# Decayed attention scores kept in their PSUM bank, with later decay products and a later fourth weight piece

## The edit

`Cm` is dropped: the decayed scores are written back into the PSUM bank that held the log decays, and `Ch` and `Cl` are taken from there. The log decays of a chunk are therefore computed one slot later, once `Cl` of the chunk before has been read out of the bank. The fourth weight piece moves from slot -1 to slot 0 and all later pieces shift with it, so that slot 29 has one too. In the start-up, POOL handles piece 2 before the first value remainder and waits for three more gate steps first, the scores of chunk 0 come before the gate transposes, one fill of `mx` is earlier, and the load of piece 3 is issued before the load of `EB`.

```diff
-        Cm = [[late(f"Cm{w}{g}", [P, 512]) for g in range(2)] for w in range(2)]
...
+            mx_act(act, 2 * HG - 1)
             act.wait_ge(g_col, 1)
...
         def g_pe_all(pe):
+            pe.wait_ge(b_uz, 1)
+            b_s_pe(pe, 0)
             pe.wait_ge(g_act, 7)
...
-            pe.wait_ge(b_uz, 1)
-            b_s_pe(pe, 0)
             pe.wait_ge(s_sel, 2 * HG)
             b_dl_pe(pe, 0)
...
-        for t in range(-1, NT):
-            if t not in (13, 29, 30, 31) and len(PIECE) + NAHEAD < NT:
+        for t in range(NT):
+            if t not in (13, 30, 31) and len(PIECE) + NAHEAD < NT:
                 PIECE[t] = len(PIECE) + NAHEAD
...
             for g in range(2):
-                ge(pe, b_D, 2 * t + g - 1)
+                ge(pe, b_Cl, 2 * t + g - 1)
                 dl = bank[:, g, :]
...
-                nc.scalar.copy(Ch[2 * (t % 2) + g][:, :], Cm[t % 2][g][:, :]).then_inc(b_Ch, 1)
+                nc.scalar.copy(Ch[2 * (t % 2) + g][:, :], bank[:, g, :]).then_inc(b_Ch, 1)
...
-                ge(dve, b_Ch, 2 * t + g - 3)
-                ge(dve, b_Cl, 2 * t + g - 3)
...
-                nc.vector.scalar_tensor_tensor(by4(Cm[t % 2][g][:, :]), bank[:, 4:8, g * P:(g + 1) * P], SCALE,
+                nc.vector.scalar_tensor_tensor(by4(bank[:, g, :]), bank[:, 4:8, g * P:(g + 1) * P], SCALE,
                                                by4(Dm[t % 2][g][:, :]), ALU.mult, ALU.mult).then_inc(b_C, 1)
...
-                nc.vector.tensor_tensor(Cl[k][:, :], Cm[t % 2][g][:, :], Ch[k][:, :], ALU.subtract).then_inc(b_Cl, 1)
+                nc.vector.tensor_tensor(Cl[k][:, :], bank[:, g, :], Ch[k][:, :], ALU.subtract).then_inc(b_Cl, 1)
...
-                ge(pe, b_D, 2 * NT)
+                ge(pe, b_Cl, 2 * NT)
...
-            if 1 <= t + 3 < NT:
-                b_dl_pe(pe, t + 3)
+            if 1 <= t + 2 < NT:
+                b_dl_pe(pe, t + 2)
...
+            w_sync(sp, 3)
             b_e_sync(sp, 0)
-            for n in range(3, NAHEAD + 2):
-                w_sync(sp, n)
...
-            mx_act(act, 2 * HG - 1)
             w_store(act, 1)
...
-            pool.wait_ge(g_dve, 10)
+            pool.wait_ge(g_dve, 14)
             w_pool(pool, 1)
+            w_pool(pool, 2)
             b_v_pool(pool, 0)
             pool.wait_ge(g_cols, 2)
             b_kw_pool(pool, 0)
-            w_pool(pool, 2)
```

## The computation

```python
log_D = where(tril, cs[:, :, None] - cs[:, None, :], -inf) + ig[:, None, :]
max_log_D = max(log_D, axis=-1, keepdims=True)
D_mat = exp(log_D - max_log_D)
C = einsum('hsd,htd->hst', qh, kh) / sqrt(DH) * D_mat
normalizer = maximum(abs(C.sum(-1, keepdims=True)), exp(-max_log_D))
h = einsum('hst,htd->hsd', C / (normalizer + EPS), vh)
x = x + tanh(g_xattn) * layernorm(h) * ln_scale
...
scores = sigmoid(layernorm(x) @ gate.T + bias); top_scores, selected = top_k(scores, 2)
for e in range(9):
    out += cw[:, e:e+1] * ((silu(xn @ w1[e].T) * (xn @ w3[e].T)) @ w2[e].T)
x = x + tanh(g_ffn) * out
```

## The kernel as it stood

| | us |
|---|---|
| median of 3 runs | 740.68 (739.95 to 740.93) |
| profiled execution | 739.62, span 737.7 |
| PE busy over the span | 647.0 (88%) |
| DVE busy | 509.3 (69%) |
| ACT busy | 383.4 (52%) |
| POOL busy | 401.3 (54%) |

### Its profile

The page is one execution under the profiler, slowest core; times in us unless marked ns, Lnnn a source line. Parts: engine busy times, 40 slices in busy tenths (PEclk is TensorE's granted clock), DMA queues, the critical chain, the costliest instruction groups (busy, mean ns, idle before and its releaser), DMA issues.

```text
span 737.7 us, 19870 instructions
## 1 busy us (share of the span) xinstructions
PE 647.0 (88%) x7020; PEld 526.7 (71%) x7020; DVE 509.3 (69%) x1393; ACT 383.4 (52%) x995; POOL 401.3 (54%) x417
## 2 busy tenths in 40 slices
PE   4918789999988982569999999999999999999993
PEld 2414466677766672358898888889888988989882
DVE  8666999888989988936565566656556565666651
ACT  4666777878778850624343443434434443443430
POOL 2055999989999940043544445353453545353342
PEclk9965555555576555589999999999999999999997
DMA  9838899879899723946898989989899898989951
GB/s 307 286 101 266 256 308 279 283 262 280 271 298 313 245 100 23 347 153 229 247 354 259 310 315 269 318 267 343 260 327 318 282 337 259 322 287 302 320 129 20
DMA packets 88483, 192.75 MB, mean 261 GB/s; under 512 B 14593, under 2 KB 48258, under 8 KB 88386
## 3 DMA queue, kind: packets, MB, share of 16 engines
q1 hardware_dynamic: 66421, 153.47, 62.3%
q0 software_dynamic: 13216, 17.94, 12.5%
q10 hardware_dynamic: 8749, 20.09, 7.0%
HBM read 153.82 MB, written 38.18 MB: 260 GB/s over the span
## 4 chain that ended last, share of the span: by engine, by line
PE 59%; POOL 18%; DVE 9%; issue 8%; DMA 2%; ACT 2%; SPq 1%; ACTq 0%; POOLq 0%; DVEq 0%
PE bank L1171 50%; POOL whl L526 7%; POOL x L767 3%; POOL vp L609 2%; PE bank L1165 2%; POOL x L770 2%; POOL qE L625 2%; PE bank L327 2%; POOL kw L617 2%; PE bank L1217 1%; DVE R L1041 1%; DMA w_d<-whl 1%; DVE Cl L644 1%; PE bank L346 1%; DMA xa<-in_x 1%
## 5 line engine op out<-in xcount | busy, mean ns | idle before, releaser
L1171 PE MATMUL bank<-xh,w 128*128 128x256 bf16 (+2 forms) x2024 | 258.2, 246 | 4.5 <-issue 3.0
L1171 PE MATMUL bank<-xl,w 128*128 128x256 bf16 (+2 forms) x1012 | 217.8, 245 | 2.5 <-issue 2.5
L1153 POOL DMA_INDIRECT out<-res,TS x73 | 115.9, 1588 | 152.7 <-DMA out<-res,TS 96.3
L1274 ACT ACTIVATE sg<-bank 128x256 f32<-128x256 f32 (+2 forms) x236 | 83.6, 354 | 218.3 <-PE bank L1171 199.8
L1171 PEld LDWEIGHTS bank<-xh,w 128*128 128x128 bf16 x2024 | 168.4, 98 | 21.4 <-issue 6.0
L1324 DVE TENSOR_TENSOR hf<-sg,bank 128x256 f32<-128x256 f32 (+1 forms) x180 | 69.7, 387 | 96.5 <-ACT sg L1274 89.1
L1143 POOL DMA_INDIRECT xg<-y_d,TG x73 | 71.9, 985 | 102.4 <-DVE cwt L1240 56.9
L1171 PE MATMUL bank<-w,hh 128*128 128x256 bf16 x756 | 124.5, 275 | 2.2 <-DVE hh L1291 2.2
L526 POOL TENSOR_TENSOR whl<-wst,whl 128x408 bf16<-128x408 f32 x96 | 95.9, 1025 | 41.6 <-ACT whl L511 40.0
L1171 PEld LDWEIGHTS bank<-xl,w 128*128 128x128 bf16 x1012 | 97.2, 98 | 9.6 <-issue 2.7
L1171 PE MATMUL bank<-w,hlo 128*128 128x256 bf16 x315 | 86.6, 275 | 0.0
(11 more groups left out here) (217 smaller groups left out, 1102.7 us busy)
## 6 DMA issues: line engine op xcount, KB each, us to landing
w<-w_d SPq DMA_DIRECT2D x46, 1408.0 KB
w<-w_d SPq DMA_DIRECT2D x46, 768.0 KB
wst<-in_wts SPq DMA_DIRECT2D x32, 612.0 KB, 5.8
w_d<-whl ACTq DMA_DIRECT2D x32, 612.0 KB, 7.1
vb<-in_kv SPq DMA_DIRECT2D x8, 528.0 KB, 5.7
xa<-in_x SPq DMA_DIRECT2D x8, 512.0 KB, 7.3
kT<-in_kv SPq DMA_DIRECT2D x8, 512.0 KB, 8.2
xc<-in_x SPq DMA_DIRECT2D x8, 512.0 KB, 7.6
```

The costliest lines, as they stand in the source:

```text
L1153: nc.gpsimd.indirect_dma_start(out, bass.IndirectOffsetOnAxis(ap=TS[a:z, c:c + 1], axis=0), res[s % 3][a:z, j, :], None, bounds_check=TOK ...
L1171: mm = nc.tensor.matmul(dst, l, r, start=(n == 0), stop=(n == len(pairs) - 1))
L1274: nc.scalar.activation(sg[n % 2][0:K, 0:W], bank[0:K, 2 + n % 4, 0:W], ACT.Silu).then_inc(f_sg, 1)
```

## A guess before measuring

From about 60 to 266 us the slowest of several nearly full engines, mainly POOL with PE as close, sets 6.6 us a chunk. Savings of 4 us (Cl, POOL) and 4 us (start) take 740.7 to 733 us, 80% range 726.5 to 740.

## Measured

New time over old: 1.0247, so slower.

The changed kernel takes 760.43 us (median of 10 runs, 751.47 to 763.3) where the kernel before takes 740.81 (10 runs, 736.96 to 742.73). The ratio is 1.0247, 95% interval 1.0203 to 1.029: slower by 2.5%, about 20 us.

A forecast was written before the change was run, and what follows sets the result against it.

The forecast's parts named there:

- the later products cost nothing: Attention chunks: bank 0's loop of products, exponential, Cm, Ch and Cl takes 3.7 us, perhaps 4.7, inside 6.6; no cost.
- The rival named in the prediction: Attention chunks: late exp delays Ch and weight cast 0.8 us, POOL waits; 0.4 us per chunk lost, 747 us; slower 0.11.
- `Cl` from PSUM: Attention chunks: Cl falls from 1.06 to 0.68 us, POOL gains too; mean 0.15 us over some 27 chunks, 4 us saved.
- The moved pieces: Start: fourth piece no longer ahead of chunk 1's POOL work (7.16 us idle, 2.79 us work); 4 us saved.
- The shared bank's wait for `Cl`: Attention chunks: decay products wait for Cl of the chunk before; the loop fits inside 6.6 us, no cost.

## Afterwards

### Why the prediction was wrong

**Main cause.** Computing the decay products of chunk t+2 in place of t+3 in TensorE's slot t makes the kernel slower by itself: with only those two lines changed it took 761.02 us against 740.22, as much as the whole change (760.43 against 740.81). Before, ScalarE's exponential found products made one slot earlier. Now it waits for products of the same slot (31.7 us idle in 140), the copy of the turned y stands behind it in ScalarE's program, and TensorE's router product, which stands ahead of the next output product, waits for that copy: 18.9 us in 15 waits, with 5.8 us in 4 more for the exponential of the logits behind the same instruction. The chunks went from 6.59 to 7.25 us. Moving the copy ahead of the exponential took the changed kernel from 760 to 748 us, while the same edit on the kernel before changed nothing (741.53 against 741.05 us). The kernel before with the late products and both ScalarE instructions, the copy and the exponential of the logits, moved ahead of the exponential of the decays took 750.25 us against 741.64: 8.6 us in place of 20.8. So about 12 us of the loss go through the router product and 8.6 another way.

**The step that failed: "the later products cost nothing".** The prediction summed the data dependence of one bank (two products, exponential, multiply, `Ch`, `Cl`: 3.7 us, with hand-overs 4.7) and set it against the 6.6 us of a chunk. The durations were about right. In the slot from 99.88 us the way from the first product of bank 0 to the end of its `Cl` took 5.7 us, more than 4.7 but inside a chunk, and TensorE had no wait for `Cl`, so this sum was beside the point. The ring that closed runs through program order: products, exponential, `vp`, copy of y, router product, transposes, output product, scores, and products again. At the half clock one turn measures 8.2 us (from one output product at 105.41 us to the next at 113.62). None of its links but the first is in the bank's data dependence. At the same clock a chunk of the kernel before took 6.66 us. TensorE was already full there (39.9 of 40 us), so each added stop was a loss; it stood 24.7 us in 140.

**The rival named in the prediction was near, but with another path and a third of the size.** It had the exponential late, `Ch` and the weight cast 0.8 us late, POOL waiting for the cast, and 747 us. POOL's wait for the cast did grow, from 4.7 to 19.9 us in 140, but the changed kernel's chain of waits from 100 to 240 us goes over TensorE and ScalarE and has no line of POOL among its largest. The 8.6 us that late products cost with the router product's waits out of the way fit the rival's path, as POOL waits 10.4 us for the cast there, but are not shown to take it.

**`Cl` from PSUM: right in the size, nothing in the time.** The prediction put `Cl` at 0.68 us and expected POOL to gain from it. `Cl` took 0.686 us in place of 1.064. These rows of its source line, before and changed, give the shortest, the median and the longest from 100 to 240 us:

```profile
L644 DVE TENSOR_TENSOR Cl<-Cm,Ch x42: 678/1195/1297, 102.0 to 235.2; 128x512 bf16<-128x512 f32 x42
```

```profile
L642 DVE TENSOR_TENSOR Cl<-bank,Ch x37: 675/682/694, 104.9 to 239.8; 128x512 bf16<-128x512 f32 x37
```

With both inputs in SBUF the shortest `Cl` took 678 ns, as long as from PSUM. So PSUM is not the faster source; what went away are the long ones. Part of POOL's gain came from the slower pace alone: with only the products late, and `Cl` still reading two SBUF tiles, POOL's multiplication of 128x256 (line 767) fell from a mean of 879 to 727 ns and its addition behind it from 1035 to 804. With the scores in the bank as well and the pace the same, the addition fell to 725 and `Cl` from 842 to 686. The Trainium skill, "GPSIMD Engine Reference", section 1 Specifications, says that GpSimd shares its SBUF interfaces with VectorE and is in contention with VectorE instructions that have two SBUF inputs; the trace agrees, as the one changed input of `Cl` took it out of that class and both engines' instructions became shorter at the same pace. The 4 us credited for it did not show: with scores in the bank and late products the ratio was 1.0278, with late products alone 1.027. An engine that waits in a ring gains nothing from shorter work off the ring.

**The moved pieces: right in size and place, but hidden.** The prediction credited 4 us at the start. With only the weight pieces and the start-up moved the kernel took 736.94 us against 740.22, and by the ratio the gain is 3.6 us (0.9951, interval 0.9935 to 0.9968). The `h` of chunk 1 shows the place; the lines are of the kernel before and of that one:

```profile
72.30 0.42 DVE L676 TENSOR_TENSOR h<-bank,n 128x256 f32<-128x256 f32 x1
```

```profile
68.64 0.42 DVE L677 TENSOR_TENSOR h<-bank,n 128x256 f32<-128x256 f32 x1
```

It came 3.7 us earlier, where chunk 0's came 0.8 us earlier; of this lead 2.3 us were left at the last chunk (266.0 against 268.3). In the changed kernel little of it is left already at chunk 1 (72.13 us). There POOL's first `qE` (the queries times `EB`) idled 6.6 us for the load of `EB`, against 3.8 us with the pieces alone, and started at 67.81 us against 64.02, as the chain of waits of the changed kernel shows:

```profile
57.97 9.77 DMA EB<-e_d
67.81 0.72 POOL qE L625
```

The prediction had seen the 7.16 us that POOL idled for the fourth piece, and not that the load of `EB`, now issued behind that of piece 3, would fill part of them. Why this load landed later in the changed kernel than with the pieces alone stays open.

**The shared bank's wait for `Cl`** was priced at nothing, and in the changed kernel TensorE has no wait for it. That holds for this order only: with the changed kernel's products put ahead of the output product in TensorE's slot the same wait took 29.4 us in 140 and the kernel 807.07 us.

**The clock is not the reason.** From 100 to 240 us TensorE's mean granted clock was 0.58 before and 0.63 in the changed kernel, with 131.3 and 115.3 us busy, so the clock softened the loss and did not make it:

```profile
100.00:240.00 140.00, 131.30 (x1403) 95.54 (x1403) 124.68 (x301) 111.03 (x237) 133.30 (x157) 0.58 0.91 285
```

```profile
100.00:240.00 140.00, 115.29 (x1233) 82.55 (x1233) 105.41 (x264) 98.17 (x209) 106.08 (x138) 0.63 0.79 248
```

**Left open.** How the last 8.6 us of the late products come about once the router product no longer waits. TensorE's granted clock was 0.54 from 100 to 240 us in that kernel, against 0.58 before, but at the half clock in both a chunk still took 6.99 us against 6.66. Over 31 steps that alone would be 10 us, by an estimate from these two stretches, so the lower clock is not needed. POOL's wait for the weight cast (10.4 us in 140 against 4.7) is the candidate; no run isolates it. That the moved exponential of the logits costs nothing by itself is not shown either.

### What to carry to other kernels

When an instruction moves later on one engine, don't stop at the data it passes on: list what stands behind its consumer in that engine's program, and ask which of these instructions the first engine waits for before it comes round again; then sum that ring at the lower clock, where a chunk here went from 6.66 to 8.4 us. The Trainium skill, "PSUM — Partial Sum Buffer", section Engine vs sequencer instructions, states that the queues of ScalarE, VectorE and GpSimd are strictly first in, first out and that TensorE's matmuls keep program order; the trace agrees, as in the slot shown the copy of the turned y stands behind both exponentials, though TensorE made its input a slot before, and moving it ahead of them was worth 10 to 12 us. Giving up a buffer by reusing a bank is cheap in access time, but it takes away the slack of a slot, and that slack was what kept the engines apart.

### What the runs showed of the hardware that was not expected

- Writing the product of scores and decays back into the PSUM bank of the log decays cost VectorE next to nothing: 699 ns against 682 with an SBUF destination, for 128x512 in f32. ScalarE's cast read it in 588 ns against 616 from SBUF.
- `Cl` from two SBUF tiles took a mean of 1064 ns in the kernel before (678 the shortest, 1297 the longest), with POOL busy 133.3 us in 140, and a mean of 842 ns in the kernel with only the late products, with POOL busy 108.9. The same instruction was shorter where POOL worked less beside it. With one input in PSUM its mean was 686 ns with POOL busy 106.1, and 686 too with scores in the bank and late products but the pieces unmoved (107.3).

```profile
L644 DVE TENSOR_TENSOR Cl<-Cm,Ch 128x512 bf16<-128x512 f32 x38 | 30.5, 842 | 11.6 <-ACT Ch L598 11.6
```
